# Graph attention with residual and layer norm: x in four loads, g's inputs reordered, the mean's matmuls moved

## The edit

x comes in four loads, and the sums of squares and the partial sums of x are made per quarter. `turns` is copied into PSUM by a product with the identity, and `top_row` is made from there with one multiply. The products for s stand behind the product that spreads the maxima. On GpSimd the partial sums of x stay ahead of g; the tree over them moves behind g and the checks. The products of the mean move from behind block 12 to behind block 30, that of the checks from behind block 29 to behind block 30. On ScalarE the second chunk's edges and the ratio take other places; on VectorE `s_top` comes after block 3.

```diff
@@ -43,23 +43,23 @@
 CHUNKS = [2, 2, 2, 2, 4, 4, 4, 4, 4, 2, 1, 1]
 FIRST = [sum(CHUNKS[:c]) for c in range(len(CHUNKS) + 1)]
 XQ = 4
-XH = 2
-
-
-
-
-ACT_ORDER = [("ratio", 0), ("edges", 2), ("high", (0, 0)), ("high", (0, 1)), ("edges", 3), ("s", 0),
+XH = 4
+
+
+
+
+ACT_ORDER = [("edges", 1), ("high", (0, 0)), ("edges", 2), ("high", (0, 1)), ("ratio", 0), ("edges", 3), ("s", 0),
              ("edges", 4), ("high", (1, 0)), ("high", (1, 1)), ("edges", 5), ("high", (2, 0)), ("high", (2, 1)),
              ("edges", 6), ("high", (3, 0)), ("high", (3, 1)), ("edges", 7), ("edges", 8), ("edges", 9), ("edges", 10),
              ("edges", 11), ("root", 0)]
 G_ORDER = [("scale", (0, 0)), ("scale", (0, 1)), ("low", (0, 0)), ("low", (0, 1)), ("scale", (1, 0)), ("scale", (1, 1)),
            ("scale", (2, 0)), ("scale", (2, 1)), ("low", (1, 0)), ("low", (1, 1)), ("scale", (3, 0)), ("scale", (3, 1)),
            ("low", (2, 0)), ("low", (2, 1)), ("low", (3, 0)), ("low", (3, 1))]
-MEAN_AT = 12
-CHECKS_AT = 29
-
-
-AT = {0: "top spread"}
+MEAN_AT = 30
+CHECKS_AT = 30
+
+
+AT = {0: "top spread", 3: "s summed"}
 DVE_ORDER = []
 for _b in range(FIRST[-1]):
     DVE_ORDER.append(("code", _b))
@@ -168,6 +168,8 @@
         p_own_t = early[0:D, 3, :]
         p_s = early[:, 3, 0:T]
         p_stats = early[0:2, 1, 0:P]
+
+        p_turns = early[0:2, 1, P:P + 4]
         p_top = early[:, 2, 0:4]
         p_a1 = early[0:D, 2, P:2 * P]
         p_checks = early[0:1, 2, 3 * P:3 * P + T + 2 * XH + 1]
@@ -189,6 +191,7 @@
         a_ready = sem("a_ready")
         a_spread = sem("a_spread")
         turns_ready = sem("turns_ready")
+        turns_copied = sem("turns_copied")
         xa_ready = [sem(f"xa_ready{q}") for q in range(XQ)]
         s_summed = sem("s_summed")
         sc_ready = sem("sc_ready")
@@ -305,6 +308,9 @@
             nc.tensor.matmul(p_a1, a_row[:, 0:D], ones[0:1, :], start=True, stop=True).then_inc(a_spread, 1)
             nc.tensor.matmul(p_a2_dve, ones[0:1, :], a_row[:, D:2 * D], start=True, stop=True).then_inc(a_spread, 1)
 
+            pe.wait_ge(turns_ready, 3)
+            nc.tensor.matmul(p_turns, ident[0:2, 0:2], turns[:, :], start=True, stop=True).then_inc(turns_copied, 1)
+
             pe.wait_ge(x_loaded[0], 16)
             for t in range(T):
                 last = nc.tensor.transpose(p_own_t[:, t * P:(t + 1) * P], xs[:, t, :], ident[:, :])
@@ -317,13 +323,13 @@
             nc.tensor.transpose(p_stats, stats[:, :], ident[:, :]).then_inc(stats_turned, 1)
             pe.wait_ge(turns_ready, 5)
             nc.tensor.matmul(p_top, ones[0:1, :], log_row[:, :], start=True, stop=False, skip_group_check=True)
+            pe.wait_ge(top_step, 2)
+            nc.tensor.matmul(p_top, ones[0:2, :], top_row[:, :], start=False, stop=True, skip_group_check=True)\
+                .then_inc(top_spread, 1)
             for t in range(T):
                 last = nc.tensor.matmul(p_s[:, t:t + 1], own_t[:, t * P:(t + 1) * P], a1_rep[:, 0:1],
                                         start=True, stop=True)
             last.then_inc(s_summed, 1)
-            pe.wait_ge(top_step, 2)
-            nc.tensor.matmul(p_top, ones[0:2, :], top_row[:, :], start=False, stop=True, skip_group_check=True)\
-                .then_inc(top_spread, 1)
 
             def products(b, t):
                 rows = slice(t * P, (t + 1) * P)
@@ -400,10 +406,9 @@
 
             act.wait_ge(own_turned, 1)
             nc.scalar.copy(own_t[:, :], p_own_t).then_inc(own_t_ready, 1)
-            squares(0)
-            squares(1)
+            for h in range(XH):
+                squares(h)
             edges(0)
-            edges(1)
             act.wait_ge(top_ready, 1)
             for w, scale in enumerate((-1.0, -SLOPE)):
                 nc.scalar.activation(g32[:, w, :, D], nd[:, :], ACT.Exp, bias=bias[:, w:w + 1], scale=scale)\
@@ -491,14 +496,13 @@
             dve.wait_ge(stats_turned, 1)
             nc.vector.tensor_reduce(top_col[:, :], p_stats, AX_X, ALU.max).then_inc(top_step, 1)
             dve.wait_ge(top_step, 1)
-            dve.wait_ge(turns_ready, 5)
-            dve.wait_ge(consts_ready, 2)
-            nc.vector.scalar_tensor_tensor(out=top_row[:, :], in0=turns[:, :], scalar=top_col[:, :], in1=ones[0:2, 0:4],
-                                           op0=ALU.mult, op1=ALU.mult).then_inc(top_step, 1)
+            dve.wait_ge(turns_copied, 1)
+            nc.vector.tensor_scalar(top_row[:, :], p_turns, top_col[:, :], None, ALU.mult).then_inc(top_step, 1)
             dve.wait_ge(srep_summed, 1)
             until("top spread")
             dve.wait_ge(top_spread, 1)
             nc.vector.tensor_copy(top[:, :], p_top).then_inc(top_ready, 1)
+            until("s summed")
             dve.wait_ge(s_summed, 1)
             dve.wait_ge(top_ready, 1)
             nc.vector.tensor_scalar(s_top[:, :], p_s, top[:, 0:1], MAX_TOP, ALU.add, ALU.min).then_inc(s_top_ready, 1)
@@ -636,20 +640,15 @@
                 preset(nc.gpsimd, q, preset_by_gpsimd)
 
 
-            for h in range(XH):
+            def sum_quarter(h):
                 first, end = h * (NB // XH), (h + 1) * (NB // XH)
                 mid = (first + end) // 2
                 pool.wait_ge(x_loaded[h], 16)
                 nc.gpsimd.tensor_tensor(x_sums[:, first // 2:end // 2, :], xs[:, first:mid, :], xs[:, mid:end, :], ALU.add)\
                     .then_inc(x_summed, 1)
-            pool.wait_ge(x_summed, XH)
-            left, step = NB // 4, XH
-            while left > 1:
-                nc.gpsimd.tensor_tensor(x_sums[:, 0:left, :], x_sums[:, 0:left, :], x_sums[:, left:2 * left, :], ALU.add)\
-                    .then_inc(x_summed, 1)
-                left, step = left // 2, step + 1
-                pool.wait_ge(x_summed, step)
-            nc.gpsimd.tensor_tensor(mean_rows[:, 0:D], x_sums[:, 0, :], x_sums[:, 1, :], ALU.add).then_inc(mean_ready, 1)
+
+            for h in range(XH):
+                sum_quarter(h)
 
             def scale_x(q, w):
 
@@ -673,6 +672,15 @@
                                     ALU.is_lt, ALU.mult).then_inc(checked, 1)
             nc.gpsimd.tensor_scalar(checks[:, T + 2 * XH:], top[:, 0:1], top[:, 1:2], MAX_SPREAD, ALU.add, ALU.is_le)\
                 .then_inc(checked, 1)
+
+            pool.wait_ge(x_summed, XH)
+            left, step = NB // 4, XH
+            while left > 1:
+                nc.gpsimd.tensor_tensor(x_sums[:, 0:left, :], x_sums[:, 0:left, :], x_sums[:, left:2 * left, :], ALU.add)\
+                    .then_inc(x_summed, 1)
+                left, step = left // 2, step + 1
+                pool.wait_ge(x_summed, step)
+            nc.gpsimd.tensor_tensor(mean_rows[:, 0:D], x_sums[:, 0, :], x_sums[:, 1, :], ALU.add).then_inc(mean_ready, 1)
 
             for t in range(T):
                 if t in ADD_BY_GPSIMD:
```

## The program it belongs to

```python
def gat(h, adj, a):                      # h is x
    a1, a2 = a[:64, 0], a[64:, 0]
    e = (h @ a1)[:, None] + (h @ a2)[None, :]
    e = where(e > 0, e, 0.01 * e)
    e = where(adj > 0, e, -9e15)
    return softmax(e, axis=1) @ h

x = layernorm(x + gat(x, adj, a), axis=-1)
```

## The kernel as it stood

| what | value |
|---|---|
| time, median of 3 runs | 48.85 us (48.0 to 48.86) |
| the profiled execution's own time | 48.2 us |
| its span (first to last instruction, slowest core) | 46.0 us |
| busy: TensorE matmuls | 26.1 us (57%) |
| busy: VectorE | 33.0 us (72%) |
| busy: ScalarE | 29.4 us (64%) |
| busy: GpSimd | 34.1 us (74%) |
| DMA moved | 9.64 MB, mean 210 GB/s |

### Profiler output for the unedited kernel

How to read it: one execution, slowest core, us unless ns; L and a number is a source line. 1 busy time by engine, 2 the same in 40 slices (tenths; PEclk the granted TensorE clock), 3 DMA queues, 4 the chain that set the end, 5 groups by cost and what they waited for, 6 DMA issues and landing times.

```text
span 46.0 us, 836 instructions; the slowest of 8 cores (45.4 to 46.0 us)
## 1 busy us (share of the span) xinstructions
PE 26.1 (57%) x289; PEld 21.6 (47%) x289; DVE 33.0 (72%) x71; ACT 29.4 (64%) x45; POOL 34.1 (74%) x52
## 2 busy tenths in 40 slices
PE   0192679039940000199993799999999999000000
PEld 0242240019940000199991799999977667000000
DVE  0002997969939980769959989589699996799800
ACT  0860398209839369997999969908999801414900
POOL 3999999999998999999999999999700000396000
PEclk9999999999999999999999999999999999999655
DMA  0599969998998999999999899996100000000021
GB/s 0 97 367 328 207 228 292 303 289 310 353 250 228 378 328 314 392 349 314 328 342 335 299 328 346 289 337 225 66 21 0 0 0 0 0 21 0 7 70 44
DMA packets 2167, 9.64 MB, mean 210 GB/s; under 512 B 241, under 2 KB 370, under 8 KB 1522
## 3 DMA queue, kind: packets, MB, share of 16 engines
q1 hardware_dynamic: 2160, 9.57, 65.5%
q10 hardware_dynamic: 2, 0.00, 0.0%
HBM read 9.44 MB, written 0.13 MB: 208 GB/s over the span
## 4 chain that ended last, share of the span: by engine, by line
POOL 55%; PE 28%; DVE 5%; issue 3%; ACT 2%; ACTq 0%; POOLq 0%; DVEq 0%
POOL word L259 15%; PE acc L330 15%; POOL g L656 13%; PE acc L333 12%; POOL g L625 10%; POOL x_sums L648 5%; POOL x_sums L643 5%; PE acc L352 2%; DVE both L514 1%; POOL total L264 1%; DVE mean_var L532 1%; DVE z L523 1%; ACT res L446 1%; DVE z_stats L528 1%; POOL eps_den L681 1%
## 5 line engine op out<-in xcount | busy, mean ns | idle before, releaser
L461 DVE SCALAR_TENSOR_TENSOR adj<-early,nd,word 128x512 f32<-128x512 f32 x32 | 21.8, 742 | 3.8 <-ACT word L381 3.6
L330 PE MATMUL acc<-g,adj 128*128 128x130 f16 x128 | 17.2, 230 | 7.4 <-POOL g L625 7.3
L381 ACT ACTIVATE word<-adj 128x1024 uint8<-128x1024 int32 (+2 forms) x12 | 15.7, 1336 | 3.4 <-DMA adj<-adj_t 3.4
L330 PEld LDWEIGHTS acc<-g,adj 128*128 128x128 fp8e4 x128 | 13.1, 104 | 8.9 <-issue 6.2
L333 PE MATMUL acc<-g,adj 128*128 128x130 f16 x128 | 17.1, 230 | 0.0
L333 PEld LDWEIGHTS acc<-g,adj 128*128 128x128 fp8e4 x128 | 13.2, 103 | 0.0
L625 POOL TENSOR_TENSOR g<-g 128x520 f16<-128x520 f32 x8 | 8.9, 1151 | 0.0
L656 POOL TENSOR_TENSOR g<-xs,g 128x512 f32<-128x512 f32 x8 | 8.3, 1062 | 0.0
L259 POOL MEMSET word<- 128x2048 f32 x4 | 7.0, 1795 | 0.0
L386 ACT CAST g<-g 128x520 f16<-128x520 f32 x8 | 5.0, 634 | 1.8 <-POOL g L656 1.8
L473 DVE TENSOR_TENSOR x_a<-xs,acc 128x512 f32<-128x512 f32 x4 | 2.6, 684 | 4.7 <-DMA xs<-x_all 4.7
(11 more groups left out here) (65 smaller groups left out, 28.2 us busy)
## 6 DMA issues: line engine op xcount, KB each, us to landing
adj<-adj_t SPq DMA_DIRECT2D x5, 1024.0 KB, 19.4
adj<-adj_t SPq DMA_DIRECT2D x5, 512.0 KB, 10.3
xs<-x_all SPq DMA_DIRECT2D x2, 512.0 KB, 4.8
adj<-adj_t SPq DMA_DIRECT2D x2, 256.0 KB, 25.8
out<-res SPq DMA_DIRECT2D x1, 128.0 KB, 1.9
a_row<-a ACTq DMA_DIRECT2D x1, 0.5 KB
```

The lines of the kernel that those rows point to most:

```text
L330: nc.tensor.matmul(acc[:, t, 0:2 * W], lanes[:, b, ABOVE_LANE, rows], g[:, 0, b, :, :].rearrange("p h w -> p (h w)"), start=(b == 0), stop ...
L381: nc.scalar.activation(edge[:, chunk_blocks(c), :], adj[:, chunk_blocks(c), :], ACT.Sign)\
L461: nc.vector.scalar_tensor_tensor(out=code[:, b, :], in0=p_srep, scalar=nd[:, b:b + 1], in1=word[:, b, :], op0=ALU.is_gt, op1=ALU.add).then ...
```

## A guess before measuring

The prediction took the adjacency transfers to bound the end: about 0 for early g, +0.7 us for the mean and about +0.1 us for smaller x pieces sum to +0.8 us, giving 49.6 us, range 48.5 to 50.7.

## Measured

The changed kernel takes 49.78 us (median of 4 executions, 49.69 to 50.48) against 48.69 us before (48.00 to 48.86). The ratio compares the means of the undisturbed executions, 49.75 us for three after and 48.26 us for two before, so it is larger than the quotient of the medians, 1.022; the slowest execution after, 50.48 us, with a mean granted clock of 0.905 to 0.907 on four of its cores, is not among them. The profiled execution took 49.69 us with a span of 47.9 us on its slowest core, and 46.6 us on its fastest; before, it took 48.2 us, and the cores lay between 45.4 and 46.0 us.

What follows compares the result with a forecast made beforehand.

Steps and rivals of the forecast that it cites:

- The end hangs on the adjacency transfers, so g's head start is worth nothing: Front end: g some 2 us earlier, but the last four-block chunk's landing at 31.16 us sets the end; worth about 0.
- The mean costs 0.7 us at its new place: TensorE between blocks 30 and 31: the mean's eight matmuls, with only about 0.2 us to spare there, add 0.7 us.
- The smaller x pieces delay the landings by a tenth, perhaps up to one microsecond: DMA: four x loads halve the pieces per partition and may delay every later landing; about +0.1 us, up to +1.
- top_row should shrink to some tenths: Before g: top_row's 1.20 us for a 2x4 tile falls to a few tenths; part of the gain worth about 0.
- The other side: GpSimd's g through TensorE's backlog sets the end, the 2 us reach it, mean hidden: 47.6 us; faster by over 2%: 0.12.

## Afterwards

### Why the time came out as it did

The main cause of the slower time (49.78 against 48.69 us, ratio 1.031) is that the products for the mean, and with them those for the checks, were moved between the last two blocks, where TensorE has no backlog to hide them in. The distance from VectorE's last code to the first copy of a finished tile grew from 0.38 to 1.34 us, on every one of the eight cores. Moving only the mean's products in the kernel before made that distance 1.10 us and the ratio 1.026 (1.018 to 1.035). Undoing the tree, mean and check placement in the changed kernel, with all else kept, brought the distance back to 0.38 us and the ratio to 1.006 (1.001 to 1.011).

Point by point:

- *The end hangs on the adjacency transfers, so g's head start is worth nothing.* Right for the slowest core. g started 2.6 us earlier (12.36 against 14.98 us), where 2 us were forecast, and ScalarE's wait for the last large chunk only grew, from 1.18 to 1.65 us; VectorE's last code ended at 38.25 us on the mean of the cores before and at 38.43 us after. Not right for every core: where chunks land early, the edges of before waited behind g in ScalarE's order (six of its eight cores ran the last twelve codes nearly without a pause from 30.02 to 30.32 us, 15.1 or 15.2 us behind the start of g), and with early g and x in two loads one core's span fell to 44.8 us where no core of before is under 45.4. The time is the slowest core's, so this was lost.
- *The mean costs 0.7 us at its new place.* The mechanism was right and the size of this term too: 0.72 us measured alone. What the sum left out is the move of the check products from block 29 to block 30, which adds 0.24 us on top of the mean (1.34 less 1.10). Without the mean there they cost next to nothing: with the mean's products at block 24 and the checks still behind block 30 the distance was 0.41 us, 0.03 us above that of before. The sum was 0.8 us; the medians differ by 1.1 us. That the forecast of 49.6 us came within 0.2 us of 49.78 is in part luck: the 0.8 us stood on a base of 48.85 us, where the comparison has 48.69, and it held 0.1 us for a delay that no run bears out, in place of the checks' 0.24 us.
- *The smaller x pieces delay the landings by a tenth, perhaps up to one microsecond.* The direction of this step was not borne out: four loads alone gave a ratio of 1.002 (0.995 to 1.008), and the DMA rate in the stretch from 9.4 to 15 us was 311 GB/s after and 287 before. Their small cost sits on GpSimd: four partial sums take 2.77 us where two took 2.48. The average start on the last large chunk did move in the profiled executions, from 30.84 to 31.12 us, but between two variants with the same four loads it moved more: 31.50 us with the mean at block 24, 30.82 us with 40 unread products besides.
- *top_row should shrink to some tenths.* It did, from 1.20 to 0.21 us. Before, it began at 10.72 us and ended at 11.92, just as GpSimd's two sums ended (9.43 plus 2.48 us); with its tensor in PSUM it ran while the four sums went on. With only x put in four loads in the kernel before, the same operation from SBUF took 0.61 to 1.96 us on the eight cores and ended on all of them at 12.21 to 12.24 us, as the four sums did. The Trainium skill, SBUF — State Buffer, section "SBUF: two separate sides", tells of a port pair that VectorE and GpSimd lock for a whole instruction, and counts a VectorE operation with two SBUF inputs against a GpSimd one that reads SBUF among the cases. The trace agrees with 1.20 against 0.21 us, and shows a longer wait than for one instruction: an operation that came during the first or second of GpSimd's sums was held until the last had ended. No run changed that operand alone.
- *The other side.* The strongest case for a faster kernel, 47.6 us through g's early start, failed at the landings, and the part of it that would have been left meets something that the prediction did not have: TensorE running dry. With the mean moved to block 24 in the changed kernel the distance went back to 0.41 us on four of the eight cores, and still the time was 51.07 us, as the granted clock fell to half on single cores around a hole, a stretch of 1 to 2 us in which TensorE had nothing to do. Filling the holes with 40 products that nobody reads brought 48.42 us, on another chip.

What stays open: why a core falls and its neighbour with an equal hole does not (in one execution, core 7 idled for 1.70 us and kept its clock, and core 5 fell after 1.63 us), and how much of the rise beyond 0.96 us (1.1 us between the medians, 1.5 us between the means behind the ratio) is the scatter of the landings. Moving the mean alone also raised the time by more than its 0.72 us: by 1.1 us between the medians.

### What to carry to other kernels

Work that nobody waits for belongs where its engine has a backlog, not at the last place where its inputs are sure to be there; read the slack per block from the rate of the engine that feeds it (here 0.67 us of VectorE per block, 5.36 us for eight, against about 0.46 of TensorE, eight products 0.057 us apart), and count everything that moves with it. Before an early stage is sped up, find which input ends the wait in the last stage, and on the slowest core: here it was a transfer. And an engine that gets its work sooner than it is fed can lose more through the clock than the head start is worth.

### What the runs showed of the hardware

TensorE's granted clock fell from 1.00 to 0.5, so from 2.4 to 1.2 GHz, in the middle of the block products of kernels with early g, on single cores of either die and not on whole dies. The traces hold six such falls. Before each, TensorE had a hole, that is, it stood idle once for 1.0 to 2.3 us, in one case twice (1.0 and 0.7 us); on one core the clock fell 0.3 us before the hole of 2.28 us ended, on the others 0.1 to 2.3 us after the last hole, and it stayed at half for 3.3 to 6.9 us although TensorE was busy nearly all that time. Equal holes on other cores passed without a fall (1.70 us on one core; 1.0 to 1.5 us on all eight cores of the changed kernel's profiled execution; up to 1.24 us near 25 us in the kernels with late g), so a hole is not the whole of it. Mean clocks under 0.925 appeared in 6 of 32, 4 of 40 and 4 of 32 core executions of the three kernels with early g, and in none of 96 of one of them with its holes filled (on another chip), nor in any of the kernels where g came as late as before; these show a clock of 1.00 throughout from 14 to 38 us on every core of their profiled executions.

A small VectorE operation that reads two tensors in SBUF (2x4, 0.21 us when nothing is in its way) took up to 1.96 us while GpSimd added tensors in SBUF back to back, and ended when the last of these sums did. From PSUM it took 0.21 us on all eight cores during the same sums.

The Trainium skill, TensorE: Matmul & The Clock Gate, section "What's actually happening", says that the half rate is the default and that activity lifts it; this trace has the same two levels, and the starts of products 0.108 us apart at 0.5 and 0.057 us at 1.00. The same page, in "HAM oscillation — how this bites in real kernels", tells of a kernel whose clock falls again and again as its matmuls wait for data. The falls here came in kernels that wait for data too, but once in a core's execution, around single holes of 1.63 and 2.28 us.
